# Feed-forward stages: the value products of a step stand directly ahead of its masks and scores, and ScalarE copies the values first

## The chip, the cores and the metric

One NeuronCore of a Trainium2 chip runs the whole program in one launch. The metric is the device time of an execution in microseconds. The names of the engines in the profile are PE (TensorE matmul), PEld (TensorE weight load), DVE (VectorE), ACT (ScalarE), POOL (GpSimd) and SP (SyncE, which issues the DMAs).

## The reference

The network has four blocks on an input of 4 x 1024 tokens of 128 features: a gated recurrence ("attn_a"), a feed-forward block ("ffn"), causal attention ("attn_b") and the same feed-forward block again. Each runs on a normalised input and adds its result to the residual. The change is in the two ffn blocks alone. Each of them has two layers of this form:

```python
h = shift_token(x)                         # second half of the features one token late
q, k, v = split(h @ wqkv, 3)               # 8 heads of 64
q, k = rotary(l2norm(q) * qs), rotary(l2norm(k) * ks)
sim = masked(q @ k.T)                      # windows of 64 tokens, each with the one before
x = x + (softmax(sim) @ v) @ wo
h = layernorm(shift_token(x))
a, g = split(h @ w1 + b1, 2)               # 341 columns each
x = x + (a * gelu(g)) @ w2 + b2
```

## The kernel before, in words

`ffn_stage` works on 128 tokens of one batch row at a time, a tile. Tiles are numbered by layer, then position, then batch row: 2 x 8 x 4 = 64 tiles per stage. The four tiles of one position (a group, g) share one feed-forward pass of 512 columns. The loop `for i in STEPS` stands once for each engine, and every engine runs its own instructions in that written order; semaphores alone tie the engines together. In step i different tiles are at different phases: tile i + 2 is projected, tile i + 1 is turned, tile i is scored, tile i - 1 has its probabilities turned, and tile i - 2 is multiplied with the values.

On PE a step is: `project_qk(i + 2)` (L367, four instructions, two for each fp32 product), `attend(i - 2)` (L437, the value products: 32 instructions with weights of 64 columns), `project_v(i + 2)` (L376), `score(i)` (L400 puts the masks into PSUM as bf16 products of 64x64, L409 adds 32 score instructions on 64x64), `turn_probs(i - 1)` (L421, eight transposes) and `turn(i + 1)` (L386, eight transposes of the new queries and keys). The pieces of the feed-forward pass are put between them by `mlp_at(i, phase)`, which gives a group in one step of four. With k = i modulo 4: the third gate product, "gate2", and value2 at k = 0; value1, value0 and the output projection wo (L531) at k = 1; centring (L493) and mean (L543) at k = 2; w2 (L486) and the other two gate products ("gate10") at k = 3. Gate and value products are all in `hidden`, L442. Gate2 stands behind `attend` and waits for the second gelu of its group (`pe.wait_ge(gelu, 3 * g + 2)`), because it writes the PSUM bank that the second gelu reads.

The PSUM tensor w0 holds the raw queries and keys and later the turned probabilities. w1 has two banks: bank 0 for values, then turned queries; bank 1 for the result of `attend`, then turned keys.

On ACT a step is: at k = 0 a table load, three gelus (L596) and a table load back; at k = 3 the two functions of the layer norm; then SQ, the square of the raw queries and keys (L612), the copy OT of attend's result (L620), the copy Vcur of the values (L629), the exponentials of tile i (L576) and the copy QT of the turned queries (L646). On DVE: the reciprocal (L710), the rotary products (L722, L725), the scaling of QK (L741), the row maxima NM (L747), the MLP result (L756, k = 3), the copy PT of the turned probabilities (L764), the sums and their clamp (L774, L777) and the key copy KT (L786). On POOL: the normalisation of the probabilities (L819), the rotary sum (L825) and RN, a power (L831). SP sends the values of a tile to the shifted buffer Voff (L296, L298) once they are copied and once the same step's `attend` has released the buffer.

The waits that the change and the prediction touch: `project_v(i + 2)` needs the QT copy of tile i (`qt`), `turn_probs(i - 1)` needs the normalised probabilities (`normed`) and the square of tile i + 2 (`squared`), `turn(i + 1)` needs the copies of both w1 banks (`v_read`, `ot`), and `project_qk(i + 2)` needs the PT copy of tile i - 2 (`pt`).

Of the kernel before, what the change touches and what calls it, by code (L numbers as in the profile page):

```python
# [7 lines left out]
NB, T = 4, 1024  # L8
# [6 lines left out]
ACT = mybir.ActivationFunctionType  # L15
# [126 lines left out]
def ffn_stage(nc, d, keep, stage):  # L142
# [5 lines left out]
    with nc.cleanup_on_exit(), ExitStack() as ctx:  # L148
# [24 lines left out]
        Vcur = sb("Vcur", [P, 2, NB, INNER])  # L173
# [10 lines left out]
        w0_ps, w1_ps, s_ps, m_ps = (ps(n, [P, 2, 512]) for n in ("w0", "w1", "s", "m"))  # L184
# [8 lines left out]
        s_voff = [sem(f"voff{b}") for b in range(NB)]  # L193
        qk_mm, squared, roped, sumsq, clamped, rope_sum, rnorm, scaled = (
            sem(n) for n in ("qk_mm", "squared", "roped", "sumsq", "clamped", "rope_sum", "rnorm", "scaled"))
        turned, qt, kt, v_mm, v_read = (sem(n) for n in ("turned", "qt", "kt", "v_mm", "v_read"))
        scores, negmax, probs, rden, normed = (
            sem(n) for n in ("scores", "negmax", "probs", "rden", "normed"))
        p_turned, pt, o, ot = (sem(n) for n in ("p_turned", "pt", "o", "ot"))
# [12 lines left out]
        def real(x):  # L212
            return 0 <= x < TILES

        def place(x):
            return x // (NT * NB), x // NB % NT, x % NB
# [34 lines left out]
        def norm_at(i):  # L251
            return i + EARLY if EARLY <= i + EARLY < NT and i >= 0 else None
# [68 lines left out]
        def _(pe):  # L321
# [102 lines left out]
            def attend(x):  # L424
                l, t, b = place(x)
                g = x // NB
                pe.wait_ge(pt, x + 1)
                pe.wait_ge(s_voff[b], 16 * (2 * g + 1))
                pe.wait_ge(kt, min(x + 3, TILES))
                if x >= 1:  # L430
                    pe.wait_ge(ot, x)
                for p in range(NPAIR):
                    for w in range(2):
                        for e in range(2):
                            head = slice((2 * p + e) * DH, (2 * p + e + 1) * DH)
                            values = Vcur[:, g % 2, b, head] if w else Voff[:, b, head]
                            last = pe.matmul(w1_ps[e * DH:(e + 1) * DH, 1, p * P + w * WIN:p * P + (w + 1) * WIN], values,  # L437
                                             PT[:, e, p, w * WIN:(w + 1) * WIN], start=True, stop=True)
                last.then_inc(o, 1)

            def hidden(g, half, j):
                pe.matmul(mlp_bank(g, half, j), W1[:, g // NT, half, j, :], HN[:, :], start=True, stop=True)\  # L442
                  .then_inc(gate_mm if half else value_mm, 1)
# [7 lines left out]
            for i in STEPS:  # L451
                g = mlp_at(i, "value1")
                if g is not None and g < LAST:
                    pe.wait_ge(gelu, 3 * g + 3)
                    hidden(g, 0, 1)
                if real(i + 2):
                    project_qk(i + 2)
                if norm_at(i) is not None:
                    norm_centre(norm_at(i))
                if real(i - 2):  # L460
                    attend(i - 2)
                g = mlp_at(i, "gate2")
                if g is not None and g < LAST:
                    pe.wait_ge(gelu, 3 * g + 2)
                    hidden(g, 1, 2)
                if real(i + 2):
                    project_v(i + 2)
                g = mlp_at(i, "value0")
                if g is not None and g < LAST:
                    pe.wait_ge(hid, 3 * g + 1)  # L470
                    hidden(g, 0, 0)
                if real(i):
                    score(i)
                if i == -1:
                    fold_bias()
                if norm_at(i) is not None:
                    norm_mean(norm_at(i))
                g = mlp_at(i, "w2")
                if g is not None:
                    pe.wait_ge(hid, 3 * g + 3)  # L480
                    if g + 1 < LAST:
                        pe.wait_ge(lnvar, g + 2)
                    if g == 0:
                        pe.wait_ge(s_w2, 16)
                    for j in range(NHC):
                        last = pe.matmul(m_ps[:, 1, :], W2[:, g // NT, j, :], AG[:, j, :], start=(j == 0),  # L486
                                         stop=(j == NHC - 1))
                    last.then_inc(w2_mm, 1)
                g = mlp_at(i, "centre")
                if g is not None:  # L490
                    pe.wait_ge(u, g + 1)
                    pe.wait_ge(s_h2[g % 2], 32 * (g // 2 + 1))
                    pe.matmul(m_ps[:, 0, :], keep["centre"][:, :], H2[:, :], start=True, stop=True).then_inc(centre_mm, 1)  # L493
                g = mlp_at(i, "value2")
                if g is not None and g < LAST:
                    pe.wait_ge(gelu, 3 * g + 1)
                    hidden(g, 0, 2)
                if real(i - 1):
                    turn_probs(i - 1)
                g = mlp_at(i, "gate10")  # L500
                if g is not None:
                    pe.wait_ge(hn, g + 1)
                    if g % NT == 0:
                        pe.wait_ge(s_w1, g // NT + 1)
                    if g == LAST:
                        pe.wait_ge(pt, TILES)
                        pe.wait_ge(ot, TILES)
                        pe.wait_ge(kt, TILES)
                        pe.wait_ge(qt, TILES)
                        pe.wait_ge(probs, 2 * TILES)  # L510
                    elif g >= 1:
                        pe.wait_ge(ynext, g)
                    hidden(g, 1, 1)
                    hidden(g, 1, 0)
                    if g == LAST:
                        hidden(g, 1, 2)
                        hidden(g, 0, 2)
                        hidden(g, 0, 1)
                        hidden(g, 0, 0)
                if real(i + 1):  # L520
                    turn(i + 1)
                g = mlp_at(i, "wo")
                if g is not None:
                    pe.wait_ge(ot, NB * (g + 1))
                    if g >= 1:
                        pe.wait_ge(hid, 3 * g - 1)
                    else:
                        pe.wait_ge(n_out, NT)
                        pe.wait_ge(s_wo, 16)
                    for p in range(NPAIR):  # L530
                        last = pe.matmul(m_ps[:, 0, :], Wo[:, g // NT, p, :], OT[:, g % 2, p, :, :], start=(p == 0),  # L531
                                         stop=(p == NPAIR - 1))
                    last.then_inc(wo_mm, 1)
                g = mlp_at(i, "mean")
                if g is not None:
                    pe.wait_ge(sq2, g + 1)
                    if g >= 1:
                        pe.wait_ge(hid, 3 * g)
                    else:
                        pe.wait_ge(n_ln, NT)  # L540
                    if g == LAST:
                        pe.wait_ge(ynext, g)
                    pe.matmul(m_ps[:, 1, :], keep["mean"][:, :], SQ2[:, :], start=True, stop=True).then_inc(mean_mm, 1)  # L543

        @block.scalar
        def _(act):
# [40 lines left out]
            for i in STEPS:  # L587
# [19 lines left out]
                if real(i + 2):  # L607
                    x = i + 2
                    act.wait_ge(roped, x + 1)
                    if x >= 1:  # L610
                        act.wait_ge(sumsq, x)
                    act.activation(SQ[:, :, :, :].rearrange("p c h e -> p c (h e)"), w0_ps[:, :, :], ACT.Square)\  # L612
                       .then_inc(squared, 1)
                if real(i - 2):
                    x = i - 2
                    g, b = x // NB, x % NB
                    act.wait_ge(o, x + 1)
                    if g >= 2:
                        act.wait_ge(wo_mm, g - 1)
                    act.activation(OT[:, g % 2, :, b, :], w1_ps[:, 1, :].rearrange("p (q c) -> p q c", c=P), ACT.Copy)\  # L620
                       .then_inc(ot, 1)
                if real(i + 2):
                    x = i + 2
                    act.wait_ge(v_mm, x + 1)
                    if x >= NB:
                        act.wait_ge(s_voff[x % NB], 16 * (2 * (x // NB) - 1))
                    if x >= 2 * NB:
                        act.wait_ge(o, x - 2 * NB + 1)
                    act.activation(Vcur[:, x // NB % 2, x % NB, :], w1_ps[:, 0, :], ACT.Copy).then_inc(v_read, 1)  # L629
                g = mlp_at(i, "centre")  # L630
                if g is not None:
                    act.wait_ge(centre_mm, g + 1)
# [8 lines left out]
                if real(i + 1):  # L641
                    x = i + 1
# [1634 lines left out]
```

## Time and profile before

| what | value |
|---|---|
| median of 3 timed runs | 2247.53 us (2243.55 to 2248.66) |
| span of the profiled execution, first to last instruction | 2242.3 us |
| PE busy | 2064.8 us, 92% of the span |
| DVE busy | 1792.0 us, 80% |
| ACT busy | 1390.5 us, 62% |
| POOL busy | 1233.3 us, 55% |
| mean granted TensorE clock | 0.973 |
| first and last qk product (L367) | 176.4 and 2168.8 us |

The first ffn stage lies between about 176 and 920 us of the span, the second ends at about 2225 us; in between is attn_b. Busy shares are averages over stages with different limits. A matmul's end is modelled, so the starts of PE's rows are the safer numbers; a timeline row "x4" merges four consecutive instructions of a line, and its second column runs from the first start to the last end. In square brackets a row gives the idle time of its engine before it and who ended it.

### The profile page before, as it was taken

The numbers are of one execution on the slowest core, as the hardware profiler recorded it, in microseconds if no ns is written. First come the engines' busy times: TensorE is split into PE (matmuls) and PEld (weight loads), VectorE is DVE, ScalarE is ACT, GpSimd is POOL, SyncE is SP. The second block draws the span as 40 slices with busy tenths as digits, with TensorE's granted clock in tenths as the row PEclk, the third lists the DMA queues.
The fourth block names the chain that finished last, engine by engine and source line by source line (L and its number), as shares of the span: only waits on it lengthen the run. The fifth ranks groups of instructions, "written<-read, shape, count | busy, mean of one in ns | idle before, by whom it ended". The sixth has DMA issues, their size and how long they took to land. (4 is left out here: it accounts for less than half of the span.)

```text
span 2242.3 us, 44709 instructions
## 1 busy us (share of the span) xinstructions
PE 2064.8 (92%) x16567; PEld 1059.9 (47%) x16567; DVE 1792.0 (80%) x2386; ACT 1390.5 (62%) x3475; POOL 1233.3 (55%) x633
## 2 busy tenths in 40 slices
PE   5677899999999997899999999967999999999997
PEld 2224555555555553443333333314555555555554
DVE  6986889899899993666777777717899899899993
ACT  8455566666666664446666666665666756766663
POOL 0217777777777772135121221128777787777770
PEclk9899999999999999889999999999999999999998
DMA  2004112112112110402111111113111111111111
GB/s 62 0 6 121 35 34 47 35 34 48 35 36 47 35 34 19 130 29 88 55 48 52 54 36 46 32 55 87 31 43 42 35 44 39 34 44 39 35 34 43
DMA packets 86075, 101.14 MB, mean 45 GB/s; under 512 B 13817, under 2 KB 59841, under 8 KB 83557
## 3 DMA queue, kind: packets, MB, share of 16 engines
q1 hardware_dynamic: 83429, 96.58, 16.8%
q8 instruction: 135, 2.21, 0.4%
q10 hardware_dynamic: 2432, 1.70, 0.3%
q14 instruction: 79, 0.65, 0.1%
HBM read 35.98 MB, written 8.39 MB: 20 GB/s over the span
## 5 line engine op out<-in xcount | busy, mean ns | idle before, releaser
L831 POOL TENSOR_TENSOR ffn_RN<-ffn_SS,ffn_mhalf 128x16 f32<-128x16 f32 x128 | 372.5, 2910 | 279.3 <-DVE ffn_SS L777 278.9
L1956 DVE TENSOR_REDUCE attn_b_NX<-attn_b_s 128x1 f32<-128x512 f32 (+3 forms) x608 | 381.3, 660 | 132.0 <-PE attn_b_s L1652 126.8
L825 POOL TENSOR_TENSOR ffn_QK<-ffn_T 128x1024 f32<-128x1024 f32 x128 | 421.6, 3294 | 17.6 <-DVE ffn_T L725 17.4
L576 ACT ACTIVATE ffn_PB<-ffn_s,ffn_NM 128x128 f32<-128x128 f32 x1024 | 360.8, 386 | 101.1 <-DVE ffn_NM L747 101.1
L1867 ACT ACTIVATE attn_b_PT<-attn_b_s 128x1024 f32<-128x1024 f32 (+3 forms) x352 | 298.2, 870 | 192.4 <-PE attn_b_s L1684 188.0
L612 ACT ACTIVATE ffn_SQ<-ffn_w 128x1024 f32<-128x1024 f32 x128 | 131.2, 1025 | 312.0 <-DVE ffn_T L725 311.7
L819 POOL TENSOR_TENSOR ffn_PB<-ffn_PB,ffn_RDEN 128x1024 f32<-128x1024 f32 x128 | 243.7, 1904 | 25.1 <-DVE ffn_RDEN L710 25.1
L367 PE MATMUL ffn_w<-ffn_Wqkv,ffn_H 128*128 128x512 f32 x512 | 244.2, 600 | 10.4 <-ACT ffn_SQ L612 4.7
L576 ACT ACTIVATION_READ_ACCUMULATOR ffn_PB<-ffn_s,ffn_NM 128x1 f32 x1024 | 231.0, 226 | 0.0
L1652 PE MATMUL attn_b_s<-attn_b_KS,attn_b_QS 72*128 72x512 bf16 (+3 forms) x768 | 220.6, 336 | 6.2 <-DVE attn_b_NX L1956 5.5
L741 DVE TENSOR_TENSOR ffn_QK<-ffn_QK,ffn_RN 128x1024 f32<-128x1024 f32 x128 | 222.4, 1738 | 0.4 <-POOL ffn_RN L831 0.3
L764 DVE COPY ffn_PT<-ffn_w 128x1024 f32<-128x1024 f32 x128 | 156.2, 1220 | 76.1 <-PE ffn_w L421 72.6
L2080 POOL TENSOR_SCALAR_AFFINE_SELECT attn_b_PT<-attn_b_PT 128x512 f32<-128x512 f32 x104 | 66.8, 642 | 252.6 <-ACT attn_b_PT L1867 251.4
L1684 PE MATMUL attn_b_s<-attn_b_QS,attn_b_KS 75*128 75x512 bf16 (+3 forms) x768 | 186.9, 333 | 5.9 <-ACT attn_b_PT L1867 4.8
L442 PE MATMUL ffn_m<-ffn_HN,ffn_W 128*114 128x512 f32 x360 | 185.9, 613 | 6.4 <-ACT ffn_G L596 3.7
L722 DVE TENSOR_TENSOR ffn_T<-ffn_w,ffn_rope 128x1024 f32<-128x1024 f32 x128 | 154.8, 1210 | 36.6 <-PE ffn_w L367 36.4
L1702 PE MATMUL attn_b_o<-attn_b_PT,attn_b_VQ 128*32 128x512 f32 (+3 forms) x1536 | 166.2, 505 | 3.8 <-POOL attn_b_PT L2080 3.5
L725 DVE TENSOR_TENSOR ffn_T<-ffn_w,ffn_rope 128x512 f32<-128x512 f32 x256 | 163.7, 681 | 0.0
L747 DVE TENSOR_REDUCE ffn_NM<-ffn_s 128x8 f32<-128x1024 f32 x128 | 155.6, 1215 | 9.6 <-PE ffn_s L409 9.6
L774 DVE TENSOR_REDUCE ffn_SS<-ffn_SQ 128x16 f32<-128x1024 f32 x128 | 154.6, 1208 | 2.2 <-ACT ffn_SQ L612 2.2
L437 PEld LDWEIGHTS ffn_w<-ffn_PT,ffn_Voff 128*64 128x64 f32 x2048 | 107.3, 137 | 100.7 <-issue 94.4
L421 PEld LDWEIGHTS ffn_w<-ident,ffn_PB 128*128 128x128 f32 x1024 | 117.4, 143 | 75.4 <-issue 60.5
(257 smaller groups left out, 3756.4 us busy)
## 6 DMA issues: line engine op xcount, KB each, us to landing
ffn_Voff<-ffn_Vcur SPq DMA_DIRECT2D x248, 128.0 KB, 2.3
attn_b_QS<-attn_b_qk_parts SPq DMA_DIRECT2D x48, 192.0 KB
attn_b_KS<-attn_b_qk_parts SPq DMA_DIRECT2D x48, 192.0 KB
ffn_H<-ffn_Y SPq DMA_DIRECT2D x64, 128.0 KB, 2.5
ffn_H<-ffn_U SPq DMA_DIRECT2D x64, 128.0 KB, 2.5
attn_b_qk_parts<-attn_b_RP SPq DMA_DIRECT2D x6, 768.0 KB, 4.3
ffn_rope<-in_ffn_rope_dram SPq DMA_DIRECT2D x4, 1024.0 KB, 7.9
attn_b_rope<-attn_b_OS SPq DMA_DIRECT2D x252, 16.0 KB
```

What stands on the lines that cost most here:

```text
L367: last = pe.matmul(w0_ps[:, c, :], H1[:, g % 2, b, :], Wqkv[:, l, c, :], start=True, stop=True)
L442: pe.matmul(mlp_bank(g, half, j), W1[:, g // NT, half, j, :], HN[:, :], start=True, stop=True)\
L576: last = act.activation(PB[:, x % 2, e, p, :], s_ps[:, e, p * P:(p + 1) * P], ACT.Exp, bias=NM[:, x % 2, e, p:p + 1], accum_out=DEN[:, x % ...
L741: dve.tensor_tensor(qk, qk, RN[:, x % 2, :].unsqueeze(2).broadcast_to([P, 2 * NH, DH]), ALU.mult)\
L819: pool.tensor_tensor(probs_x, probs_x, by, ALU.mult).then_inc(normed, 1)
L825: pool.tensor_tensor(QK[:, x % 2, :, :, :].rearrange("p c q k -> p (c q k)"), T1[:, :, :, :].rearrange("p c h k -> p (c h k)"), T2[:, :, : ...
L831: pool.tensor_tensor(RN[:, x % 2, :], SS[:, x % 2, :], mhalf[:, :], ALU.pow).then_inc(rnorm, 1)
L1652: last = pe.matmul(bank[:, q * width:(q + 1) * width], QS[0:KS9, m % RING, g + q, i * P:(i + 1) * P], KS[0:KS9, m % RING, g + q, lo:hi], s ...
L1684: last = pe.matmul(bank[:, q * pitch + lo:q * pitch + hi], KS[:, n % RING, g + q, j * P:(j + 1) * P], QS[:, n % RING, g + q, j * P + lo:j ...
L1702: last = pe.matmul(o_ps[half][VCOLS * g:VCOLS * (g + 1), lo - half * 512:512], VQ[:, n % 2, g, j, :], PT[:, j % 2, g, lo - j * P:hi - j * ...
L1867: act.activation(PT[:, j % 2, g:g + pack, 0:width], s2_ps[k % 2][:, 0:pack * pitch].rearrange("p (q w) -> p q w", q=pack)[:, :, 0:width], ...
L1956: dve.tensor_reduce(NX[:, m % 2, c, g:g + pack, i], s1_ps[k % 2][:, 0:pack * (hi - lo)].rearrange("p (q w) -> p q w", q=pack), AX_X, ALU.m ...
```

## The change

On PE `attend(i - 2)` moves from behind `project_qk` to directly ahead of `score(i)`, past gate2, `project_v` and value0. On ACT the copy of the values moves ahead of the copy of attend's result. The waits move with their instructions; no other line is touched.

```diff
@@ PE
                 if norm_at(i) is not None:
                     norm_centre(norm_at(i))
-                if real(i - 2):
-                    attend(i - 2)
                 g = mlp_at(i, "gate2")
                 if g is not None and g < LAST:
                     pe.wait_ge(gelu, 3 * g + 2)
...
                 if g is not None and g < LAST:
                     pe.wait_ge(hid, 3 * g + 1)
                     hidden(g, 0, 0)
+                if real(i - 2):
+                    attend(i - 2)
                 if real(i):
                     score(i)
@@ ACT
+                if real(i + 2):
+                    x = i + 2
+                    act.wait_ge(v_mm, x + 1)
...
+                    act.activation(Vcur[:, x // NB % 2, x % NB, :], w1_ps[:, 0, :], ACT.Copy).then_inc(v_read, 1)
                 if real(i - 2):
                     x = i - 2
                     g, b = x // NB, x % NB
                     act.wait_ge(o, x + 1)
...
                     act.activation(OT[:, g % 2, :, b, :], w1_ps[:, 1, :].rearrange("p (q c) -> p q c", c=P), ACT.Copy)\
                        .then_inc(ot, 1)
-                if real(i + 2):
...
```

## Rows read from the trace of the kernel before

**Rows 1.** Busy time by stretch: us, busy by engine (instructions), clock, DMA.
```profile
404.00:820.00 416.00, 414.42 (x3896) 240.30 (x3895) 378.25 (x474) 276.78 (x877) 322.70 (x120) 1.00 0.17 39
...
612.89:654.58 41.69, 41.55 (x393) 24.11 (x391) 37.68 (x47) 27.76 (x89) 32.23 (x12) 1.00 0.17 40
```

**Rows 2.** What L442 waited for: releaser, us in total, times.
```profile
  ACT ffn_G L596: 12.5, 33
```

**Rows 3.** PE in order of time, steps k1 to k3: start, us, instruction.
```profile
622.90 1.88 PE L367 MATMUL ffn_w<-ffn_Wqkv,ffn_H 128*128 128x512 f32 x4
...
627.71 0.41 PE L400 MATMUL ffn_s<-ffn_masks,identb 64*64 64x512 bf16 x4
...
628.92 1.09 PE L421 MATMUL ffn_w<-ident,ffn_PB 128*128 128x128 f32 x8
...
630.75 3.60 PE L531 MATMUL ffn_m<-ffn_OT,ffn_Wo 128*128 128x512 f32 x8
634.19 1.88 PE L367 MATMUL ffn_w<-ffn_Wqkv,ffn_H 128*128 128x512 f32 x4
...
638.13 0.41 PE L400 MATMUL ffn_s<-ffn_masks,identb 64*64 64x512 bf16 x4
...
642.92 1.88 PE L367 MATMUL ffn_w<-ffn_Wqkv,ffn_H 128*128 128x512 f32 x4
...
646.93 0.41 PE L400 MATMUL ffn_s<-ffn_masks,identb 64*64 64x512 bf16 x4
```

**Rows 4.** PE in order of time at the stage's end, step 62.
```profile
2179.28 0.34 PE L437 MATMUL ffn_w<-ffn_PT,ffn_Voff 128*64 128x64 f32 x4
...
2180.36 0.41 PE L400 MATMUL ffn_s<-ffn_masks,identb 64*64 64x512 bf16 x4
```

**Rows 5.** PE in order of time, step k0.
```profile
612.89 1.88 PE L367 MATMUL ffn_w<-ffn_Wqkv,ffn_H 128*128 128x512 f32 x4
614.70 0.34 PE L437 MATMUL ffn_w<-ffn_PT,ffn_Voff 128*64 128x64 f32 x4
...
615.88 1.11 PE L442 MATMUL ffn_m<-ffn_HN,ffn_W 128*114 128x512 f32 x2
616.84 1.02 PE L376 MATMUL ffn_w<-ffn_Wqkv,ffn_H 128*128 128x512 f32 x2
617.79 0.41 PE L400 MATMUL ffn_s<-ffn_masks,identb 64*64 64x512 bf16 x4
...
619.00 1.11 PE L442 MATMUL ffn_m<-ffn_HN,ffn_W 128*114 128x512 f32 x2
620.16 1.07 PE L421 MATMUL ffn_w<-ident,ffn_PB 128*128 128x128 f32 x8
```

**Rows 6.** ACT in order of time, steps k0 and k3.
```profile
612.65 0.60 ACT L646 ACTIVATE ffn_QT<-ffn_w 128x512 f32<-128x512 f32 x1 [0.54 <-PE ffn_w L386]
...
614.56 1.27 ACT L596 ACTIVATE ffn_G<-ffn_m,ffn_B 114x512 f32<-114x512 f32 x2
...
619.04 1.03 ACT L612 ACTIVATE ffn_SQ<-ffn_w 128x1024 f32<-128x1024 f32 x1
...
643.75 0.65 ACT L646 ACTIVATE ffn_QT<-ffn_w 128x512 f32<-128x512 f32 x1
```

**Rows 7.** DVE in order of time, steps k0 and k3.
```profile
621.27 1.23 DVE L764 COPY ffn_PT<-ffn_w 128x1024 f32<-128x1024 f32 x1 [0.90 <-PE ffn_w L421]
...
623.65 0.17 DVE L777 TENSOR_SCALAR ffn_SS<-ffn_SS 128x16 f32<-128x16 f32 x1
...
651.03 0.75 DVE L756 SCALAR_TENSOR_TENSOR ffn_U<-ffn_m,ffn_COLS,ffn_U 128x512 f32<-128x512 f32 x1
```

**Rows 8.** POOL in order of time, step k1.
```profile
626.78 1.90 POOL L819 TENSOR_TENSOR ffn_PB<-ffn_PB,ffn_RDEN 128x1024 f32<-128x1024 f32 x1
```

**Rows 9.** PE in order of time, step 64 of the second stage.
```profile
2198.74 1.97 PE L442 MATMUL ffn_m<-ffn_HN,ffn_W 128*114 128x512 f32 x4
2200.55 1.04 PE L421 MATMUL ffn_w<-ident,ffn_PB 128*128 128x128 f32 x8
```

More of the change, by code:

```diff
@@ L613, in _ @@
                        .then_inc(squared, 1)
+                if real(i + 2):
+                    x = i + 2
+                    act.wait_ge(v_mm, x + 1)
+                    if x >= NB:
+                        act.wait_ge(s_voff[x % NB], 16 * (2 * (x // NB) - 1))
+                    if x >= 2 * NB:
+                        act.wait_ge(o, x - 2 * NB + 1)
+                    act.activation(Vcur[:, x // NB % 2, x % NB, :], w1_ps[:, 0, :], ACT.Copy).then_inc(v_read, 1)
                 if real(i - 2):
@@ L621, in _ @@
                        .then_inc(ot, 1)
-                if real(i + 2):
[L623 to L629, printed above, removed]
                 g = mlp_at(i, "centre")
```

## The prediction

> **What bounds the kernel now.** I read the page's busy line first (PE leads it, table above), then the busy times of single stretches, then the time-ordered instructions of PE, ACT, DVE and POOL over four steps of a feed-forward stage. In mid-stage PE is busy for 414.42 of 416 us at a granted clock of 1.00 (the 2.4 GHz level), and a cycle of four steps takes 41.69 us, in which PE is busy for 41.55 and DVE for 37.68 [rows 1]. The pattern repeats with this period from about step 8 to step 61 of both stages; I call its steps k0 to k3, by their number modulo 4. So PE in program order sets the time, and what counts is each wait at the head of its queue. One is there already: the gate and value products (L442) stood 33 times behind ScalarE's gelu, 12.5 us in all [rows 2]; 30 of these are the third gate product of k0 ("gate2").
>
> **The removed switch.** The value products (attend, L437) use the array as 128x64 tiles, masks and scores as 64x64, everything else as a whole. Before, a step switches four times: in and out of attend, in and out of the scores. After, three times, since attend and masks adjoin. The prices, by starts of groups:
> - An undisturbed fp32 product of 512 columns takes 0.43 us: the output projection's eight instructions start at 630.75 and the next group at 634.19, 3.44 us / 8 [rows 3]. So the four instructions of qk (L367) take 1.72, the two of project_v (L376) 0.86, those of value0 0.86.
> - Attend with masks directly behind it, start to start: 2179.28 to 2180.36, 1.08 us [rows 4]. This border stands already in the last steps of a stage, so the new neighbourhood has a measured price.
> - Entering a tiled form behind a 512-column product costs 0.09 more: qk starts at 612.89, attend at 614.70, 1.81 against 1.72 [rows 5].
> - Step k2, qk to masks: 634.19 to 638.13, 3.94 before [rows 3]; 1.72 + 0.86 + 0.09 + 1.08 = 3.75 after. It saves 0.19 (0.09 is the entry, 0.10, by difference, the way out). Step k1, with value0 besides: 622.90 to 627.71, 4.81 before, 4.61 after, 0.20 saved. Step k3: 642.92 to 646.93, 4.01 before, 3.75 after, but with a new wait: project_v stands right behind qk and needs QT, which ScalarE copies until 643.75 + 0.65 = 644.40 [rows 6], behind the start of the last qk instruction. Attend covered that. I take 0.10 (bounds 0, and 0.52, a product with its switch, should QT slip), which leaves 0.16.
>
> The Trainium skill, "TensorEngine Tiling (Array Packing)", Key Properties, says that a change of the tiling mode drains the engine. By it one drain fewer per step speaks for this change: if a drain were the whole 0.52 us from the last qk instruction's start to attend, 120 moved steps would give 62 us and 2185. The trace agrees with the rule, not with that price, since 0.43 of the 0.52 is the product itself.
>
> **What the removed cover costs in k0.** Before: qk 612.89, attend 614.70, gate2 615.88, project_v 616.84, masks 617.79 [rows 5]. Gate2 needs the second gelu, whose input lies in the same PSUM bank. ScalarE's path to it starts at PE's turn: QT copy at 612.65 (0.54 us idle before it, for PE), a table load, two gelus that end at 614.56 + 1.27 = 615.83 [rows 6]. Gate2 starts 0.05 later. The change moves nothing of this path, so gate2 still starts at 615.88, while qk is through at 612.89 + 1.72 = 614.61: PE idles 1.27 us where attend ran, and project_v, attend, masks and scores are queued behind the waiting product. Then come gate2 (0.96 to the next start), project_v with the entry (0.95), attend (1.08): masks at 618.87, **1.08 us later** instead of 0.19 sooner.
>
> The rest of the cycle gives part of it back. k0: value2 at 620.08 (was 619.00), turn_probs 0.96 behind it at 621.04. It was at 620.16 because it waited 0.20 for ScalarE's square, which ends at 619.04 + 1.03 = 620.07 and hasn't moved [rows 5, 6]: +0.88, at its end +0.85. k1: that end releases DVE's PT copy at 621.27, the sums, the clamp at 623.65 [rows 7], then POOL's RN and its normalisation, 626.78 to 628.68 [rows 8], which k1's turn_probs at 628.92 [rows 3] must await. Of the 0.24 between them some 0.06 is the signal's way, as for gate2, so 0.18 is slack: turn_probs comes at +0.85 - 0.18 = +0.67, and what k1 saves becomes waiting. k2: -0.19, +0.48. k3: PE alone would be at +0.32, but DVE's work from qk to its write of the MLP result at 651.03 [rows 7] starts with qk at +0.48, and k3's gate products wait for that write. The next k0 starts about **0.47 us late**: 42.16 instead of 41.69.
>
> **ScalarE's swap** (V copy ahead of OT copy) I cost at nothing: both stand behind the square, project_v's result is older than that, and in k0 attend ends near 618.9, the square at 620.07. Turn waits for both copies, whose sum is unchanged; without that cover OT would hold turn for a copy, 0.60 as QT's of the same shape [rows 6]. The V copy releases two Voff transfers on SP's queue sooner; they wait for the same step's attend too, which is over by then, and what they bring is read four steps later. POOL issues nothing new.
>
> **The sum.** Per stage: 13 full cycles x 0.47 = 6.1; the last, cut-off cycle 0.67; the last gate2 (step 64) loses its cover as well: it starts at 2198.74 and turn_probs at 2200.55 [rows 9], attend comes in between, 1.08 and a switch, 1.2. Steps 2 to 7, where no feed-forward work is due, save up to 6 x 0.19 = 1.15; some of their turn_probs wait for POOL, so I take 0.4 (bounds 0 and 1.15). 6.1 + 0.67 + 1.2 - 0.4 = 7.6; two stages 15.2. The profiled execution's span goes from 2242.3 to 2257.5. The median of the runs shown lies 5.2 above that span (start and end of the program lie around it, and executions differ), so I predict 2247.5 + 15 = **2262 us**.
>
> Bounds: if k1's saving counts after all and DVE holds nothing, a cycle grows by 0.88 - 0.20 - 0.19 - 0.16 = 0.33 and the sum is 26 x 0.33 + 2.9 = 11.5 (2259); with ends of stages free, 8.6 (2256). If k2 and k3 give nothing back, 0.67, 20.3 (2268). The likeliest case's own range is 2255 to 2269.
>
> **Rivals.**
> 1. Faster: gate2's wait stays covered. All 60 moved steps of each stage save 0.19: 22.8 us, 2225. For it: PE bounds the stage, and the new border has a measured low price. It decides if the gelus end by 614.61, 1.22 us before they do. Against it: ScalarE waits for PE's turn ahead of them and has a table to load. Chance 0.12.
> 2. No change: gain and loss cancel. All of k1 to k3 is saved (0.20, 0.19 and, without QT's wait, 0.26), the cycle grows by 0.88 - 0.65 = 0.23, the stage's start saves its full 1.15 and its end hides the last gate2: 26 x 0.23 - 2.3 = 3.7, 2251. For it: 0.2 us decide it. Against it: POOL's chain in k1. Chance 0.14.
> 3. Heavier: nothing is given back, since DVE, busy for 90% of a cycle, runs behind PE: 26 x 1.08 + 2.9 = 31, 2278. Against it: turn_probs of k0 waits 0.20 now, and k2 waits for nothing between qk and masks. Chance 0.06.
>
> **How the numbers follow.** The forecast has 0.68. Measurements of this kernel tell about 0.2% (4.5 us) from no change. Faster by more is rival 1, 0.12; within it rival 2, 0.14; slower the forecast and rival 3, 0.74. The range of 8 in 10 leaves out rival 1 and most of rival 3: 2248 to 2272.
>
> **What would show it.** Right: PE idle for about 1.27 us ahead of gate2, put down to ScalarE's gelu, some 30 times, so 36 to 40 us in place of 12.5; masks 1.08 behind attend's start in every step; k2's qk to masks 3.75; k1's turn_probs waiting for POOL; a cycle near 42.2. Wrong: a cycle below 41.7, gelus that end before qk does, over 0.2 us more between attend and masks, or an OT copy that holds turn.

## The result, and the profile after

The changed kernel takes **2277.66 us** (median of 5 runs, 2267.92 to 2279.2) against 2247.53 us before (5 runs): a ratio of 1.0117, 95% interval 1.0094 to 1.014, so it is slower by 21 to 31 us. The forecast of 2262 had the right sign, and its mechanism is in the trace; the time lies 15.7 above it and above the range's end of 2272. The profiled execution of the changed kernel was the shortest of the five, 2267.92 us with a span of 2266.2, 23.9 more than the span before; the sums below are made against that span.

Busy time by stretch of the changed kernel: the middle of the first stage, one cycle from k0 to k0, and its four steps.

```profile
410.00:826.00 416.00, 403.30 (x3877) 240.25 (x3878) 372.67 (x468) 272.22 (x862) 318.66 (x120) 1.00 0.17 39
618.80:661.01 42.21, 40.88 (x392) 24.32 (x391) 37.58 (x47) 27.77 (x89) 32.12 (x12) 1.00 0.17 39
...
618.80:629.55 10.75, 9.64 (x98) 5.74 (x97) 7.34 (x9) 9.04 (x22) 7.92 (x3) 1.00 0.12 27
629.55:640.93 11.38, 11.34 (x101) 6.60 (x100) 11.09 (x15) 6.49 (x26) 8.82 (x4) 1.00 0.22 48
640.93:649.46 8.53, 8.53 (x95) 5.50 (x94) 7.83 (x11) 4.29 (x16) 7.31 (x3) 1.00 0.26 63
649.46:661.01 11.55, 11.37 (x101) 6.49 (x100) 11.32 (x14) 7.94 (x30) 8.07 (x3) 1.00 0.10 23
```

The cycle is 42.21 us long where it was 41.69 [rows 1], and PE's busy time in it falls from 41.55 to 40.88: PE now waits inside the cycle. Of the 1.33 us in which it is not busy, 1.11 lie in the first step, k0.

PE of the changed kernel in order of time (start, us, instruction, idle time before it): k0, the front of k1, and a pair of rows of each later step.

```profile
618.80 1.88 PE L367 MATMUL ffn_w<-ffn_Wqkv,ffn_H 128*128 128x512 f32 x4
621.80 1.11 PE L442 MATMUL ffn_m<-ffn_HN,ffn_W 128*114 128x512 f32 x2 [1.11 <-ACT ffn_G L596]
622.75 1.02 PE L376 MATMUL ffn_w<-ffn_Wqkv,ffn_H 128*128 128x512 f32 x2
623.70 0.34 PE L437 MATMUL ffn_w<-ffn_PT,ffn_Voff 128*64 128x64 f32 x4
...
624.78 0.41 PE L400 MATMUL ffn_s<-ffn_masks,identb 64*64 64x512 bf16 x4
...
626.95 1.04 PE L421 MATMUL ffn_w<-ident,ffn_PB 128*128 128x128 f32 x8
...
629.55 1.88 PE L367 MATMUL ffn_w<-ffn_Wqkv,ffn_H 128*128 128x512 f32 x4
...
634.16 0.41 PE L400 MATMUL ffn_s<-ffn_masks,identb 64*64 64x512 bf16 x4
...
635.49 1.09 PE L421 MATMUL ffn_w<-ident,ffn_PB 128*128 128x128 f32 x8
636.57 1.09 PE L386 MATMUL ffn_w<-ident,ffn_QK 128*128 128x128 f32 x8
...
640.93 1.88 PE L367 MATMUL ffn_w<-ffn_Wqkv,ffn_H 128*128 128x512 f32 x4
...
644.68 0.41 PE L400 MATMUL ffn_s<-ffn_masks,identb 64*64 64x512 bf16 x4
...
649.46 1.88 PE L367 MATMUL ffn_w<-ffn_Wqkv,ffn_H 128*128 128x512 f32 x4
...
653.25 0.41 PE L400 MATMUL ffn_s<-ffn_masks,identb 64*64 64x512 bf16 x4
```

In k0 gate2 starts 3.00 us after qk, at the very distance of before (2.99 [rows 5]), but nothing stands in between: qk's products take 1.72 by their starts, so 1.28 are empty (1.27 forecast); the profile, with its modelled ends, puts 1.11 us of idle time down to the gelu. The second gelu ends at 621.75 (ACT, L596), 0.05 before gate2. Masks come 5.98 after qk, where they came 4.90. In k2 and k3 the steps are shorter, qk to masks 3.75 and 3.79 (3.94 and 4.01 before [rows 3]).

What the matmuls of L442 waited for over the whole program of the changed kernel, PE's rows alone (releaser, us, times):

```profile
  ACT ffn_G L596: 37.3, 30
...
  DVE ffn_Y L756: 2.6, 14
  DVE ffn_AG L674: 2.2, 2
  DVE ffn_U L756: 1.8, 10
```

The 12.5 us in 33 waits of before [rows 2] hold those of the weight loads too (8.8 in 30, under attend's work); for the matmuls alone they were 3.7 in 3. With the weight loads the changed kernel has 99.5 in 60, but matmuls and their weight loads wait in part at the same time, so 37.3 is what PE stood. The 30 waits for the gelu are the 30 gate2 products that lost their cover. The three lines for DVE are new: one wait for AG in each stage, and 24 short ones for the MLP result (L756).

The places where the two profiled executions part, as differences of time from landmark to landmark (first qk product of a step, last residual sum of a stage, which before falls at 891 and 2228.5 us; attn_b's products begin at 893.85, not near 920):

| stretch | stage 1 | stage 2 | predicted for each |
|---|---|---|---|
| to step 8 | -0.2 | +0.4 | -0.4 |
| steps 8 to 12, the first full cycle | +2.1 | +0.5 | +0.47 |
| steps 12 to 60, twelve cycles | +6.2 | +7.0 | +5.6 |
| step 60 to the end of the stage | +5.0 | +2.5 | +1.9 |

Together 23.5 of the 23.9 us; the rest lies outside the two stages. Predicted were 15.2, so 8.3 us are to be explained. The stretch to step 8 says little: with PE's order untouched (experiment 3) it reads 0.0 and +5.2.

### The profile page after: what moved, and what is told of

Read it like the earlier page. It is cut to its first block and busy times, and to the rows that moved or that the text cites. A ratio compares the mean times of both kernels' runs of the same rounds, so it can differ in the third digit from the quotient of the medians.

```text
span 2266.2 us, 44709 instructions
## 1 busy us (share of the span) xinstructions
PE 2046.3 (90%) x16567; PEld 1066.3 (47%) x16567; DVE 1786.9 (79%) x2386; ACT 1391.3 (61%) x3475; POOL 1233.1 (54%) x633
## 5 line engine op out<-in xcount | busy, mean ns | idle before, releaser
L442 PE MATMUL ffn_m<-ffn_HN,ffn_W 128*114 128x512 f32 x360 | 186.4, 613 | 44.4 <-ACT ffn_G L596 37.3
```

## The experiments

Theory: the loss is PE's order alone, through the empty place in front of gate2 at k0 and through products that now wait at the end of a stage. Rivals: ScalarE's swap costs something (a copy of attend's result that holds turn); PE pays for the order itself, wherever attend stands. The medians of before ran between 2245.94 and 2247.15 beside these runs; each ratio is against the runs of before on the same chip. The edits are shown against the changed kernel, in experiment 5 against the kernel before.

**1. The changed kernel once more**, without an edit, to see what of the time repeats.

> The changed kernel once more, beside the others on one chip. Its profile of before showed a cycle of 42.21 us in mid-stage (41.69 before) and a span 23.9 us longer, yet its runs lie 20 to 32 us above the kernel before, and the longer ones have the lower mean granted clock (0.966 against 0.971). Theory A (lost cover of gate2 and nothing else): every run about 24 us slower than before, all alike. Theory B (A, and in the 1.27 us in which PE waits ahead of gate2 the granted clock falls now and then): 20 to 32 us slower, and the longer a run, the lower its mean clock.

2271.09 us (2270.07 to 2272.21), ratio 1.0113 [1.0099, 1.0127], span 2269.6. The mean of the twelve cycles was 42.25 and 42.24 in the two stages. So the change costs 25 to 26 us by the ratios of both measurements. The first series has a lower granted clock in its longest runs (0.966 to 0.968 over 2277 us, 0.971 at 2267.92), but the clock doesn't settle it: at the same 0.968 its runs took 2272.99 and 2277.66 and the repetition 2271.34, and the repetition's longest run has its highest clock, 0.970. The four agree within 2 us, as theory A had it; B's order of time and clock isn't in them.

**2. PE's half alone**: ScalarE copies attend's result first, as before.

```diff
@@ ACT
-                if real(i + 2):
-                    x = i + 2
-                    act.wait_ge(v_mm, x + 1)
...
                 if real(i - 2):
                     x = i - 2
                     g, b = x // NB, x % NB
                     act.wait_ge(o, x + 1)
...
+                if real(i + 2):
...
```

> The PE half of the change alone; ScalarE copies attend's result before the values, as before. Theory A: the loss is PE's order, so as slow as the full change, 2265 to 2280 us. Rival C (the swapped copies hold PE's turn and make the loss): near 2247 or faster. In k0 turn needs both copies in either case.

2270.63 us (2268.78 to 2280.3), ratio 1.0121 [1.0102, 1.014]; twelve cycles of the two stages grow by 6.3 and 6.5 us. The whole loss is there without the swap.

**3. ScalarE's half alone**: attend stands where it stood.

```diff
@@ PE: attend as before
+                if real(i - 2):
+                    attend(i - 2)
                 g = mlp_at(i, "gate2")
...
-                if real(i - 2):
-                    attend(i - 2)
                 if real(i):
                     score(i)
```

> ScalarE's swap alone, PE in the order of before. Theory A: within 0.2% of before, since the sum of the two copies ahead of PE's turn is the same. Rival C: most of the 26 us, 2260 or more.

2246.45 us (11 runs, 2244.33 to 2252.52), ratio 1.0009 [0.9999, 1.0018], cycle 41.70. The swap costs 0.2% at most; the rival on it falls.

**4. The old order in k0 alone** (step 64 is one of them): in the other three steps attend stands by the masks.

```diff
@@ PE, ahead of gate2
+                late = (g := mlp_at(i, "gate2")) is None or g >= LAST
+                if real(i - 2) and not late:
+                    attend(i - 2)
@@ PE, ahead of score
-                if real(i - 2):
+                if real(i - 2) and late:
                     attend(i - 2)
```

> The full change, but in the steps with a third gate product (k0) attend stays ahead of it. Theory A: k0 costs nothing any more (qk to masks 4.90 as before), k1 saves 0.20 of which POOL's chain lets 0.18 through, k2 0.19, k3 nothing beyond that because DVE's chain holds the next gate products: a cycle 0.37 shorter, 41.3 us, and 26 x 0.37 + 0.8 = 10 us faster than before, about 2237. Rival (the new border or project_v's wait for QT costs more than measured): no faster than before.

2239.62 us (11 runs, 2234.88 to 2243.89), ratio 0.9974 [0.9964, 0.9984]: faster than before. A cycle of this kernel, from k0 to k0:

```profile
611.77:653.14 41.37, 41.12 (x392) 24.22 (x391) 37.58 (x47) 27.64 (x89) 32.10 (x12) 1.00 0.17 40
```

So k0 alone turns the sign. The new neighbourhood gains 0.32 us in a cycle (0.37 expected), where 0.55 of savings had been counted in k1 to k3. From qk to qk, k2 gives 0.20, k3 0.11 and k1 0.05: most of k1's part is lost at `turn`, which follows turn_probs by 1.05 instead of 0.93 and starts at 628.69, 0.05 behind the end of DVE's scaled QK (L744 there, 628.64).

**5. Gate2 alone moved ahead of attend**; project_v, masks and scores stay in the order of before. This takes the cover away and gives back no switch.

```diff
@@ PE
-                if real(i - 2):
-                    attend(i - 2)
                 g = mlp_at(i, "gate2")
                 if g is not None and g < LAST:
                     pe.wait_ge(gelu, 3 * g + 2)
                     hidden(g, 1, 2)
+                if real(i - 2):
+                    attend(i - 2)
```

> The kernel before with one edit: gate2 stands ahead of attend; project_v, value0 and ScalarE's copies stay as before, so no switch is saved. It measures gate2's lost cover by itself. Theory A: PE idles 1.27 us in k0, masks come at 615.88 + 1.05 + 1.08 + 1.05 = 619.06 in place of 617.79, turn_probs of k0 1.07 later, 0.18 of it lost in POOL's slack in k1 and nothing given back in k2 and k3: a cycle of 42.58 us (0.89 more than before), 26 x 0.89 + 4 for the two stage ends = 27 us slower, about 2273. Rival (the loss comes from elsewhere in the moved order, project_v's wait for QT or value0's for DVE): near the time of before.

2280.02 us (2279.38 to 2284.49), ratio 1.0148 [1.0132, 1.0165], above the expected 2273. Its cycle, by qk products of k3 in order of time:

```profile
611.73 1.88 PE L367 MATMUL ffn_w<-ffn_Wqkv,ffn_H 128*128 128x512 f32 x4
...
654.45 1.88 PE L367 MATMUL ffn_w<-ffn_Wqkv,ffn_H 128*128 128x512 f32 x4
```

42.72 us, 1.03 more than before (0.89 expected): turn_probs of k0 comes 1.07 later, and without saved switches the later steps give next to nothing of it back. The adjoining of attend and masks is then worth 42.72 - 42.21 = 0.51 a cycle in all four steps. Experiment 4 has 0.32 for three of them, and 0.19 was counted for k0's: the two parts of the change add up.

**6. Attend in its old place in steps 64 and 65 alone**, where no tile is scored any more.

```diff
@@ PE, ahead of gate2
+                if real(i - 2) and not real(i):
+                    attend(i - 2)
@@ PE, ahead of score
-                if real(i - 2):
+                if real(i - 2) and real(i):
                     attend(i - 2)
```

> The full change, but attend keeps its old place in the last two steps of a stage, 64 and 65, where no tile is scored. The full change's trace shows two stalls there: gate2's in step 64 and, in step 65, value0 waiting for DVE's product while attend and the output projection are queued behind it (value1 and value0 spread over 2.66 us in place of 1.05). Theory A extended by this: 2 x 2.5 = 5 us less than the full change, about 2266, with the mid-stage cycle at 42.2 as in the full change. Rival (the excess at the ends is the granted clock alone): as the full change, 2271.

2268.13 us (2261.29 to 2270.43), ratio 1.0084 [1.007, 1.0099], between the expected 2266 and the rival's 2271; the trace has to decide. The stretch from step 60 to the end of the stage costs 0.8 us more than before in both stages, not 5.0 and 2.5. PE of the changed kernel in the last steps of the first stage, then of this kernel:

```profile
871.87 1.11 PE L442 MATMUL ffn_m<-ffn_HN,ffn_W 128*114 128x512 f32 x2 [1.22 <-ACT ffn_G L596]
...
874.95 1.04 PE L421 MATMUL ffn_w<-ident,ffn_PB 128*128 128x128 f32 x8
875.82 1.02 PE L442 MATMUL ffn_m<-ffn_HN,ffn_W 128*114 128x512 f32 x2
877.96 1.11 PE L442 MATMUL ffn_m<-ffn_HN,ffn_W 128*114 128x512 f32 x2 [1.12 <-DVE ffn_AG L674]
879.00 0.34 PE L437 MATMUL ffn_w<-ffn_PT,ffn_Voff 128*64 128x64 f32 x4
...
880.85 3.70 PE L531 MATMUL ffn_m<-ffn_OT,ffn_Wo 128*128 128x512 f32 x8 [0.69 <-ACT ffn_OT L628]
```

```profile
875.28 1.04 PE L421 MATMUL ffn_w<-ident,ffn_PB 128*128 128x128 f32 x8
876.15 1.02 PE L442 MATMUL ffn_m<-ffn_HN,ffn_W 128*114 128x512 f32 x2
877.63 0.34 PE L437 MATMUL ffn_w<-ffn_PT,ffn_Voff 128*64 128x64 f32 x4 [0.46 <-DVE ffn_PT L766]
...
878.72 1.11 PE L442 MATMUL ffn_m<-ffn_HN,ffn_W 128*114 128x512 f32 x2
879.66 3.60 PE L533 MATMUL ffn_m<-ffn_OT,ffn_Wo 128*128 128x512 f32 x8
```

From turn_probs to wo it is 5.90 us with the change and 4.38 without, as before the change. In step 65 value0 (the row at 877.96) now stands ahead of the last attend, and it needs what DVE writes for it (AG) behind the PT copy that attend alone needs. Attend is queued behind it, the copy of attend's result follows, and wo waits for that copy. That is 1.52 us per stage, in both stages. The ends are 4.2 and 1.8 us shorter than the changed kernel's; besides the 1.52, gate2's wait in step 64 (1.22 in the first row above, 0.51 here) and the granted clock lie in that.

**7. A spare product in the empty place**: the full change, with one extra product of the value projection in k0, between qk and gate2; project_v overwrites its result later. It covers part of the wait (PE works there), while ScalarE still sets its end.

```diff
@@ PE, ahead of gate2
+                if (g := mlp_at(i, "gate2")) is not None and g < LAST and real(i + 2):
+                    spare_v(i + 2)
@@ PE, the new function
+            def spare_v(x):
+                pe.wait_ge(qt, x - 1)
+                pe.wait_ge(v_read, x)
+                pe.matmul(w1_ps[:, 0, :], H1[:, x // NB % 2, x % NB, :], Wqkv[:, x // (NT * NB), 2, :], start=True, stop=True)
```

> The full change with a spare copy of project_v's product (same operands, same bank, overwritten by the real one) between qk and gate2 in k0: 0.86 us of PE work inside the 1.27 us of idle time. Theory A: the cycle stays at 42.2 us, since the spare work is done when the gelu ends. Theory B (the first such wait of a stage lets the granted clock fall): steps 8 to 12 then take 0.5 us more than before in place of 2.1, and the time is 2 to 4 us below the full change, 2267 to 2269. If the clock falls as before, 2271.

2267.39 us (2263.57 to 2274.77), ratio 1.0089 [1.0072, 1.0106], as expected, though its interval overlaps the repetition's. The mean cycle stays at 42.28 and 42.25, but the first full cycle of a stage costs +0.5 us in both stages. PE in the first k0 of the first stage: the changed kernel, the same place in its second stage, then this kernel.

```profile
277.73 1.88 PE L367 MATMUL ffn_w<-ffn_Wqkv,ffn_H 128*128 128x512 f32 x4
282.42 1.11 PE L442 MATMUL ffn_m<-ffn_HN,ffn_W 128*114 128x512 f32 x2 [2.82 <-ACT ffn_G L596]
283.37 1.87 PE L376 MATMUL ffn_w<-ffn_Wqkv,ffn_H 128*128 128x512 f32 x2
...
1632.79 1.11 PE L442 MATMUL ffn_m<-ffn_HN,ffn_W 128*114 128x512 f32 x2 [2.81 <-ACT ffn_G L596]
1633.74 1.02 PE L376 MATMUL ffn_w<-ffn_Wqkv,ffn_H 128*128 128x512 f32 x2
```

```profile
282.15 1.13 PE L382 MATMUL ffn_w<-ffn_Wqkv,ffn_H 128*128 128x512 f32 x2 [0.24 <-ACT ffn_QT L653]
284.74 1.11 PE L447 MATMUL ffn_m<-ffn_HN,ffn_W 128*114 128x512 f32 x2 [1.46 <-ACT ffn_G L603]
285.69 1.02 PE L376 MATMUL ffn_w<-ffn_Wqkv,ffn_H 128*128 128x512 f32 x2
```

In a stage's first k0 the gelu comes later than in the others: gate2 waited 1.59 us there before, and 2.82 with the change. In the first stage of the changed kernel the granted clock then fell to the half level: project_v's pair took 1.87 where it takes 1.02 at the full one, and the cycle lost 1.6 us more. In the second stage the same wait of 2.81 left the clock up. With the spare product the longest wait is 1.46, and the clock held in both stages.

**8. Repairs 4 and 6 together** (old place in k0 and in steps 64 and 65).

> Both repairs: attend keeps its old place in k0 and in steps 64 and 65, and stands ahead of the masks elsewhere. Theory A: 2 x 1.5 us less than with k0 alone repaired (2239.6), 2236 to 2237, some 9 us or 0.4% faster than before. Rival: as k0 alone, 2240.

2240.83 us (2238.61 to 2245.8), ratio 0.997 [0.9959, 0.9981]: faster than before, but not the 2236 to 2237 expected, and not told apart from experiment 4. From turn_probs to wo of step 65 it is 4.38 us again (5.91 in experiment 4), so the 1.5 is gained at its place. In the first stage it doesn't reach the end of the stage, where this trace has a stretch at the half level (878 us) that experiment 4's has not.

**9. Project_v ahead of gate2**, attend by the masks in every step but 64 and 65. In k0 a piece of the step's own work stands where attend stood.

```diff
@@ PE
+                if real(i - 2) and not real(i):
+                    attend(i - 2)
+                if real(i + 2):
+                    project_v(i + 2)
                 g = mlp_at(i, "gate2")
                 if g is not None and g < LAST:
                     pe.wait_ge(gelu, 3 * g + 2)
                     hidden(g, 1, 2)
-                if real(i + 2):
-                    project_v(i + 2)
...
-                if real(i - 2):
+                if real(i - 2) and real(i):
                     attend(i - 2)
```

> The full change, but project_v stands ahead of gate2 (in k0 its 0.86 us is work of the step itself that stands where attend stood), and steps 64 and 65 keep attend's old place. Theory (what costs is the empty place in front of gate2, whatever fills it): PE idles about 0.4 us ahead of gate2 instead of 1.27, masks of k0 come about 0.2 us later than before instead of 1.1, k1 to k3 give that back as they do in the kernel with the old order in k0, the cycle is 41.4 to 41.6, no clock drop in the first k0 of a stage; 2238 to 2246. Rival (attend itself is what must stand there, since the exit from its tiled form or its early result is worth the time): the cycle stays near 42.2 and the time near that of the kernel with the old order in steps 64 and 65 alone, 2268.

2238.83 us (5 runs, 2236.23 to 2240.53), ratio 0.9965 [0.9952, 0.9979], a mean cycle of 41.38 and 41.43. PE in k0, and a cycle:

```profile
613.56 1.02 PE L376 MATMUL ffn_w<-ffn_Wqkv,ffn_H 128*128 128x512 f32 x2
614.84 1.11 PE L442 MATMUL ffn_m<-ffn_HN,ffn_W 128*114 128x512 f32 x2 [0.25 <-ACT ffn_G L598]
615.88 0.34 PE L437 MATMUL ffn_w<-ffn_PT,ffn_Voff 128*64 128x64 f32 x4
```

```profile
611.85:653.21 41.36, 40.93 (x392) 24.23 (x391) 37.58 (x47) 27.64 (x89) 32.11 (x12) 1.00 0.17 40
```

Attend need not stand in front of gate2; project_v's 0.86 us leave 0.25 of the wait. With it the adjoining of attend and masks, which the change set out with, makes the kernel faster than both.

## Why the prediction had the mechanism right and the sum too small

- **The removed switch**: right. k2 from qk to masks 3.75, as forecast; k1 4.61, as forecast; k3 3.79 against 3.85, since 0.04 and not 0.10 was lost there. What the change saves by the switches is 0.32 us in a cycle for three steps (experiment 4) and 0.51 for four (experiment 5). The Trainium skill, "TensorEngine Tiling (Array Packing)", Key Properties, has a change of the tiling mode drain the engine; the trace agrees, in that each switch taken away made its step shorter.
- **The removed cover in k0**: right, and shown by experiments 4, 5 and 9. The prediction read the 30 waits of [rows 2] as PE's; they were those of the weight loads, while attend ran, and PE itself stood in 3. Gate2 at 3.00 after qk (2.99 forecast), masks 5.98 (5.98), turn_probs 8.15 (8.15).
- **What the rest of the cycle gives back**: POOL's chain holds k1's turn_probs, which come at +0.66 (0.67 forecast; 635.49 - 618.80 against 628.92 - 612.89 [rows 3, 5]). Its share is smaller than forecast, some 0.12 (masks to turn_probs 1.33, 1.21 before), since k0 had given 0.14 back by its end (0.03 forecast). Behind it a wait was missed: k1's `turn` needs DVE's scaled QK, which now ends 17.72 after k0's qk and ended at 16.87, later by the full 0.85, for DVE works without a pause from the PT copy of k0's turn_probs to that product. `turn` starts at 636.57, 0.05 behind that end, and costs 0.15 of the cycle; k2's qk comes at +0.83, not +0.67. By the trace this falls in nearly every cycle (fence below), and in experiment 4 too (7.5 us in 31 waits); no experiment took it away. k2 gives 0.20 back and k3 0.11. The ordinary cycle grows by 0.53 instead of 0.47; with a few longer cycles, 42.3 to 42.6, the 24 of them come to 1.9 us more than forecast.

POOL's and DVE's rows behind this in k1, the changed kernel, then DVE's before; and what the weight loads of `turn` (L386) waited for in the changed kernel (releaser, us, times), where it was 2.3 us in 3 waits before:

```profile
633.53 1.90 POOL L819 TENSOR_TENSOR ffn_PB<-ffn_PB,ffn_RDEN 128x1024 f32<-128x1024 f32 x1
634.80 1.72 DVE L741 TENSOR_TENSOR ffn_QK<-ffn_QK,ffn_RN 128x1024 f32<-128x1024 f32 x1
```

```profile
628.05 1.71 DVE L741 TENSOR_TENSOR ffn_QK<-ffn_QK,ffn_RN 128x1024 f32<-128x1024 f32 x1
```

```profile
  DVE ffn_QK L741: 8.6, 31
```

- **ScalarE's swap at nothing**: right (experiment 3).
- **The sum is the step that failed**, most of all by its term for the end of a stage. It priced the last gate2 at 1.2 (measured from the gate products to turn_probs of step 64: 0.9 and 1.7) and left step 65 out, where value0 passes attend just as gate2 does; by the prediction's own rule, that each wait at the head of PE's queue counts, it belonged in. It measures 1.52 per stage, 3.0 together.
- **The clock** was in no term. A fall in the first k0 cost 1.6 us in the first stage, and in both stages of the repetition. At the end of the first stage the change's trace has another stretch at the half level (near 857 us) that before's has not; in the second it is the other way round. So the ends read +5.0 and +2.5 (+4.8 and +4.2 in the repetition), 3.8 above the forecast together, of which step 65 is 3.0. The start of a stage saved 0.2 and lost 0.4 where -0.4 was forecast, 1.0 in all; its cause is open. These are the 8.3: 1.9 for the cycles, 1.7 for the first full cycles, 3.8 for the ends, 1.0 for the starts, rounded.
- **From span to median** the sum took over the 5.2 of before. Here the median lies 11.5 above the span, 6.3 more, and that is the largest single piece of the 15.7: 8.7 are in the span, 0.7 was rounding. In the repetition the same distance is 1.5, at a span of 2269.6. The longest runs of the first series have the lower granted clock, but not in proportion (experiment 1); why its other runs are longer than its profiled one stays open.
- **The rivals**: the time lies at rival 3's 2278, not for its reason: the cycle grows by 0.52, not by 1.08. Experiment 5 is what rival 3 looks like in a trace, and it takes 2280. Rival 1 fails at its condition: the gelus end 1.2 us after qk does. Rival 2 had k1's saving come through; POOL's chain and `turn` held it.

## What to carry to other kernels

Before an instruction is moved from ahead of a waiting one, ask of every later place of its loop what it covered there, the last, half-empty iterations too: here one of four steps turned a gain of 0.3% into a loss of 1.1 to 1.2%. Move something else into the gap first; a product of the same step, needed anyway and ready early, kept the gain here (experiment 9). Price the ends of a stage from their own rows, since other waits end last there than in the middle.

## What was unexpected of the hardware

One wait cost more than its length. After PE had idled 2.8 us in front of gate2, the granted clock fell from its 2.4 GHz level to 1.2 GHz for a few us in the first stage of the changed kernel and in both stages of its repetition, and stayed up after the same wait in the second stage of the former. The windows of that cycle's start show it: the changed kernel in its first and its second stage, with a piece of the first by itself, then the kernel with the spare product (columns as in [rows 1], the clock third from the end):

```profile
277.73:291.76 14.03, 11.21 (x99) 6.57 (x98) 9.65 (x11) 10.84 (x32) 8.08 (x3) 0.88 0.09 21
283.50:286.50 3.00, 3.00 (x27) 1.50 (x27) 1.26 (x1) 2.90 (x4) 3.00 (x2) 0.50 0.00 0
1628.09:1642.12 14.03, 11.22 (x102) 6.50 (x101) 11.20 (x14) 11.97 (x36) 8.54 (x4) 1.00 0.09 20
```

```profile
280.04:294.07 14.03, 12.34 (x104) 6.79 (x103) 11.19 (x14) 11.98 (x36) 8.55 (x4) 1.00 0.09 21
```

All eleven traces together: the five kernels with a wait of 2.8 us in a stage's first k0 (the changed one, its repetition, experiments 2, 5 and 6) have the fall there in 8 of 10 stages; the six with a wait of 1.45 to 1.59 us, the kernel before among them, in none of 12. The 120 mid-stage waits of 1.1 us that lie between steps 12 and 60 of those five kernels never brought it. So after 2.8 us the fall comes mostly, not always, and what decides the single case isn't shown. The Trainium skill, "TensorE: Matmul & The Clock Gate", Part 1, says that the half rate is the default state and that activity releases the throttle. The pair with and without the spare product fits that; the second stage, as little busy as the first and at full clock, isn't explained by it.
